# Gate scores as eight more product columns, and messages scaled in place, in a graph-attention plus routed-expert kernel

## The diff under test

Two edits are made together. First, the gate weights, with the mean over the 512 columns taken off, are multiplied into fcW, and set beside W1: the product of W1 gets eight more columns, and so does the product of fcW. The two scores are added, after a correction by the tile's own scale, and the second norm's scale is multiplied in at the end. Layer two no longer turns the normalised tile back or multiplies it. Its product is made in two halves (256 and 264 columns) that go round three banks, and the sums of the nodes' own shares move to another place in the order. Folding the gate weights into fcW is done in the last nine steps of the first stage. Second, ScalarE scales the gathered rows where they lie, drains and rounds them in a pass of their own, and VectorE subtracts in one pass of 1024 columns and one of 512.

```diff
+PARTS1 = [(0, THIRD), (THIRD, 2 * THIRD), (2 * THIRD, WIDE + EXPERTS)]
+PARTS3 = [(0, D // 2), (D // 2, D + EXPERTS)]
+LATE_STEP = COUNT_STEPS + 6
+FOLD_STEP = LATE_STEP + 3 * KH
...
# ScalarE, messages
+                    for m in range(HEADS):
+                        c = slice(m * HID, (m + 1) * HID)
+                        act.activation(near_h[:, g % 2, c], near_h[:, g % 2, c], ACT.Copy, scale=alpha_t[:, s, j * HEADS + m:j * HEADS + m + 1])
+                    for m in range(2):
+                        c = slice(m * HID, (m + 1) * HID)
+                        act.activation(near_q[:, g % 2, c], near_q[:, g % 2, c], ACT.Copy, scale=alpha_q[:, s, j, m:m + 1])
                     if g >= 1:
                         act.wait_ge(sums_done, g)
-                    for m in range(HEADS):
-                        c = slice(m * HID, (m + 1) * HID)
-                        done = act.activation(msg_hi[:, c], near_h[:, g % 2, c], ACT.Copy, scale=alpha_t[:, s, j * HEADS + m:j * HEADS + m + 1])
-                    done.then_inc(msg_hi_ready, 1)
...
+                    act.drain()
+                    act.activation(msg_hi[:], near_h[:, g % 2, :], ACT.Copy).then_inc(msg_hi_ready, 1)
+                    act.activation(msgq[:], near_q[:, g % 2, :], ACT.Copy).then_inc(msg_hi_ready, 1)
...
# TensorE, first stage
+                fold(t.n - FOLD_STEP)
...
+                for part, (first, end) in enumerate(PARTS1):
+                    cols, w = bank(3 * t.s + part)[:, 0:end - first], slice(first, end)
...
# TensorE, product of layer two
-                        pe.matmul(bank(0), one_rows[:], fcb_rows[:], start=True, stop=False)
-                    for k in range(part * KH // 2, (part + 1) * KH // 2):
...
+                    q, w = 2 * t + part, slice(*PARTS3[part])
+                    if q >= 3:
+                        pe.wait_ge(copied, 3 * NT + q - 2)
                     if part == 0:
...
+                        pe.wait_ge(own_read, NT + min(t + 2, NT))
+                    cols = bank(q % 3)[:, 0:w.stop - w.start]
+                    pe.matmul(cols, one_rows[:], fcb_rows[:, w], start=True, stop=False)
+                    for k in range(KH):
+                        a = slice(k * P, (k + 1) * P)
+                        pe.matmul(cols, act_hi[:, g % 2, a], fc_hi[:, k, w], start=False, stop=False)
+                        pe.matmul(cols, act_hi[:, g % 2, a], fc_lo[:, k, w], start=False, stop=False)
+                        mm = pe.matmul(cols, act_lo[:, g % 2, a], fc_hi[:, k, w], start=False, stop=(k == KH - 1))
+                    mm.then_inc(product_done, 1)
...
-                def gate_turn(t):
...
-                def gate_product(t):
...
# TensorE, order of a tile
                 for i in range(-6, NT + 3):
                     product(i, 0)
...
                     turn(i + 1)
+                    if n == 1:
+                        own_sums(i + 2)
...
                     product(i, 2 - n)
-                    gate_turn(i - 2)
-                    gate_product(i - 3)
                     sums(i + 2)
+                    if n == 0:
+                        own_sums(i + 2)
...
# VectorE, low_messages
-                    for m in range(HEADS):
-                        c = slice(m * HID, (m + 1) * HID)
-                        dve.scalar_tensor_tensor(msg_lo[:, c], near_h[:, g % 2, c], alpha_t[:, s, j * HEADS + m:j * HEADS + m + 1], msg_hi[:, c].bitcast(F32), ALU.mult, ALU.subtract)
+                    dve.tensor_tensor(msg_lo[:], near_h[:, g % 2, :], msg_hi[:].bitcast(F32), ALU.subtract)
...
# VectorE, residual
-                    dve.tensor_tensor(result[:, t % 2, 0:D], ps[0][:, 0:D], x_plus[:, t % 2, :], ALU.add).then_inc(copied, 1)
...
+                    if part == 1:
+                        dve.tensor_tensor(gates[:, t, :], bank(q % 3)[:, D // 2:D // 2 + EXPERTS], gate_base[:, t, :], ALU.add)
+                    dve.tensor_tensor(result[:, t % 2, c], bank(q % 3)[:, 0:D // 2], x_plus[:, t % 2, c], ALU.add).then_inc(copied, 1)
...
# VectorE, order of a tile
-                    residual(i - 1)
-                    own_shares(i + 1)
-                    terms(i - 1 - 3 * n)
+                    residual(i - 1, 1)
+                    if n == 0:
+                        own_shares(i + 1)
                     gather(i + 1)
                     spread_of(i - 1)
                     copy_out(i, 0)
+                    residual(i, 0)
                     low_messages(i + 2)
                     copy_out(i, 1)
                     low(i + 1)
+                    if n == 1:
+                        own_shares(i + 2)
                     scale_of(i - 1)
```

More of the change, by code:

```diff
@@ L60 @@
 REST = H - 2 * THIRD
+PARTS1 = [(0, THIRD), (THIRD, 2 * THIRD), (2 * THIRD, WIDE + EXPERTS)]
+PARTS2 = [(n * THIRD, (n + 1) * THIRD) for n in range(3)]
+PARTS3 = [(0, D // 2), (D // 2, D + EXPERTS)]
+LATE_STEP = COUNT_STEPS + 6
+FOLD_STEP = LATE_STEP + 3 * KH
+FOLDED = 360
 class Tile:
@@ L145, in gnn_ffn_kernel @@
         w2_lo = sbw("w2_lo", [P, KH, WIDE], F32R)
-        fc_hi = sbw("fc_hi", [P, KH * D], F32R)
-        fc_lo = sbw("fc_lo", [P, KH * D], F32R)
+        fc_hi = sbw("fc_hi", [P, KH, D + EXPERTS], F32R)
+        fc_lo = sbw("fc_lo", [P, KH, D + EXPERTS], F32R)
+        gate_c = sbw("gate_c", [P, KD, EXPERTS])
+        gate_base = sbw("gate_base", [P, NT, EXPERTS])
+        x_rstd = sbw("x_rstd", [P, NT])
+        ln_scale = sbw("ln_scale", [P, NT, 2])
         ix = sbw("ix", [P, 2, NT, 2], I32)
@@ L169, in sbe @@
             return early.enter_context(nc.sbuf_tensor(name, shape, dt))
-        w1_hi = sbe("w1_hi", [P, KD, WIDE], F32R)
-        w1_lo = sbe("w1_lo", [P, KD, WIDE], F32R)
+        w1_hi = sbe("w1_hi", [P, KD, WIDE + EXPERTS], F32R)
+        w1_lo = sbe("w1_lo", [P, KD, WIDE + EXPERTS], F32R)
+        gate_in = sbe("gate_in", [P, KD, EXPERTS])
+        gate_sum = sbe("gate_sum", [P, EXPERTS])
+        fcb_col = sbe("fcb_col", [P, KD])
+        g1_hi, g1_lo = (w[:, :, WIDE:WIDE + EXPERTS] for w in (w1_hi, w1_lo))
         wa_hi = [w[:, :, H:WIDE] for w in (w1_hi, w2_hi)]
@@ L177, in gnn_ffn_kernel @@
         att_cols = sbe("att_cols", [P, 2, KH])
-        att_rows_in = sbe("att_rows_in", [2 * KH, P])
+        fcb_wide = stage[:, 2, 0:D]
+        att_rows_in = sbe("att_rows_in", [2 * KH + KD, P])
         prod = sbe("prod", [P, H])
         wa_f = sbe("wa_f", [P, KH, 2 * HEADS])
-        e_src = sbe("e_src", [P, EC], I32)
         e_dst = sbe("e_dst", [P, EC], I32)
-        e_hi = sbe("e_hi", [P, EC])
         e_code = sbe("e_code", [P, EC])
         e_lo = sbe("e_lo", [P, EC])
[L186 to L189, removed]
         e_pos = sbe("e_pos", [P, EC], I32)
@@ L207, in gnn_ffn_kernel @@
         x_norm = sbe("x_norm", [P, 2, D])
+        e_hi, e_other, e_self = (x_norm[:, 0, n * EC:(n + 1) * EC] for n in range(3))
+        e_count = x_norm[:, 1, 0:EC]
+        e_tmp, e_src = (x_norm[:, 1, n * EC:(n + 1) * EC].bitcast(I32) for n in range(1, 3))
         ln_stats = sbe("ln_stats", [P, 2, 6])
@@ L233, in gnn_ffn_kernel @@
         wa_part = sem("wa_part")
+        gate_got = sem("gate_got")
+        gate_summed = sem("gate_summed")
+        fc_turned = sem("fc_turned")
+        fc_copied = sem("fc_copied")
+        fcb_spread = sem("fcb_spread")
         fill_done = sem("fill_done")
@@ L300, in gnn_ffn_kernel @@
         m_ix = sbg("m_ix", [P, 2], I32)
-        m_row = sbg("m_row", [P, P, 2], I32)
+        m_row = own[:, 1, HEADS * P:(HEADS + 2) * P].bitcast(I32).rearrange("p (e w) -> p e w", w=2)
         m_small = sbg("m_small", [P, 3])
@@ L323, in gnn_ffn_kernel @@
         ln2 = sbg("ln2", [P, 16])
-        ln_scale = sbg("ln_scale", [P, 2, 2])
-        xT = sbg("xT", [P, D])
-        m_diag = xT[:].rearrange("p (h e) -> p h e", h=HEADS)
+        m_diag = own[:, 1, 0:HEADS * P].rearrange("p (h e) -> p h e", h=HEADS)
         m_seen = x_plus[:, 1, :].rearrange("p (h e) -> p h e", h=HEADS)
-        gate_cols = sbg("gate_cols", [P, KD, EXPERTS])
         half_neg = sbg("half_neg", [P, 1])
@@ L516, in products_of, with by_node, folded @@
         def products_of(g):
-            return 3 * min(g, NT) + max(g - NT, 0)
+            return 3 * min(g, NT) + 2 * max(g - NT, 0)
+        def by_node(n, t):
+            return bank((1, (2 * t + 1) % 3)[n])[:, 512 - 2 * HEADS:512]
+        def folded(c):
+            return bank(3 * (c % 2))[:, FOLDED + c // 2 * EXPERTS:FOLDED + (c // 2 + 1) * EXPERTS]
         def sums_of(half):
@@ L790, in _ @@
             pool.wait_ge(wa_summed, 2 * KD)
-            pieces = [(fcW, fc_hi, fc_lo, k) for k in range(KH // 2)] + [(W2, w2_hi, w2_lo, k) for k in range(KH)]
+            pieces = [(W2, w2_hi, w2_lo, k) for k in range(KH)] + [(fcW, fc_hi, fc_lo, k) for k in range(KH // 2)]
             for n, (w, hi, lo, k) in enumerate(pieces):
-                to_hi, to_lo = (a[:, k, 0:H] if w is W2 else a[:, k * H:(k + 1) * H] for a in (hi, lo))
-                if w is W2 and k >= 2:
```

(156 more changed lines are left out.)

71 lines of the change are left out of this document (25 added, 46 removed).

## The program it belongs to

```python
def gat_conv(x, src, dst, W, att_src, att_dst, bias):
    h = (x @ W).reshape(N, HEADS, HID)
    e = leaky_relu(a_src[src] + a_dst[dst], 0.2)     # a_*: sums of h * att_*
    alpha = segment_softmax(e, dst)
    out = segment_sum(alpha[:, :, None] * h[src], dst)
    return out.reshape(N, HEADS * HID) + bias

h = relu(gat_conv(layernorm(x), ..., W1, ...))       # 10000 nodes, 512 -> 1024
h = relu(gat_conv(h, ..., W2, ...))                  # 1024 -> 1024
x = x + h @ fcW + fcb                                # 1024 -> 512
gates = layernorm(x) @ gate_w                        # 512 -> 8 experts
x = x + route(layernorm(x), sinkhorn(gates), experts)
```

## Where the time went without the edit

| | us |
|---|---|
| median of three runs | 3240.26 |
| lowest, highest | 3239.88, 3246.14 |
| the profiled execution, its time | 3243.26 |
| the profiled execution, its span | 3241.5 |
| TensorE busy | 2863.4 (88%) |
| VectorE busy | 2322.5 (72%) |
| ScalarE busy | 925.9 (29%) |
| GpSimd busy | 1453.1 (45%) |

### One profiled run, no edit

The page is one execution under the profiler, slowest core; times in us unless marked ns, Lnnn a source line. Parts: engine busy times, 40 slices in busy tenths (PEclk is TensorE's granted clock), DMA queues, the critical chain, the costliest instruction groups (busy, mean ns, idle before and its releaser), DMA issues.

```text
span 3241.5 us, 50400 instructions
## 1 busy us (share of the span) xinstructions
PE 2863.4 (88%) x17059; PEld 2579.5 (80%) x17060; DVE 2322.5 (72%) x6243; ACT 925.9 (29%) x1799; POOL 1453.1 (45%) x1473
## 2 busy tenths in 40 slices
PE   8999996699999999999995598999999997117998
PEld 8999996599999999999995477777777776116776
DVE  6787785777776677667663688888888885787662
ACT  2222221222222222222220234444444443202332
POOL 6762012753443443443113755566555521006776
PEclk9999998799999999999997699999999998558999
DMA  3344553244344343443431244555555553105787
GB/s 119 121 134 138 150 157 108 77 113 117 103 123 113 110 118 101 118 118 101 122 106 57 86 147 152 166 170 166 161 165 168 164 165 137 44 0 109 139 143 131
DMA packets 219746, 400.05 MB, mean 123 GB/s; under 512 B 95778, under 2 KB 96046, under 8 KB 219480
## 3 DMA queue, kind: packets, MB, share of 16 engines
q1 hardware_dynamic: 139080, 261.43, 25.7%
q0 software_dynamic: 80400, 135.28, 18.4%
HBM read 290.20 MB, written 145.82 MB: 135 GB/s over the span
## 4 chain that ended last, share of the span: by engine, by line
PE 67%; DVE 14%; issue 7%; POOL 6%; DVEq 4%; DMA 1%; ACT 1%; POOLq 0%; SPq 0%; ACTq 0%
PE ps L1219 10%; PE ps L1221 9%; PE ps L1220 9%; PE ps L1181 4%; PE ps L1183 4%; PE ps L1182 4%; PE ps L1244 3%; PE ps L1230 3%; PE ps L1231 3%; PE ps L1232 3%; PE ps L1278 2%; PE ps L1280 2%; PE ps L1279 2%; POOL src_att L815 2%; POOL dst_att L815 2%
## 5 line engine op out<-in xcount | busy, mean ns | idle before, releaser
L1219 PE MATMUL ps<-w_hi,act_hi 128*128 128x344 f32 x1896 | 623.7, 329 | 0.0
L1221 PE MATMUL ps<-w_hi,act_lo 128*128 128x344 f32 x1896 | 606.6, 320 | 0.0
L1220 PE MATMUL ps<-w_lo,act_hi 128*128 128x344 f32 x1896 | 606.0, 320 | 0.0
L815 POOL DMA_INDIRECT near_h<-h_rows,src_ok x158 | 161.9, 1024 | 581.7 <-DVEq L1803 542.8
L1003 ACT ACTIVATE msg_hi<-near_h,alpha_t 128x256 fp32r<-128x256 f32 x632 | 269.9, 497 | 419.8 <-PE ps L1287 398.1
L815 POOL DMA_INDIRECT src_att<-att_rows,src_ok x316 | 306.7, 971 | 169.1 <-issue 95.7
L1219 PEld LDWEIGHTS ps<-w_hi,act_hi 128*128 128x128 f32 x1896 | 357.3, 188 | 2.8
L815 POOL DMA_INDIRECT dst_att<-att_rows,dst_ok x316 | 317.9, 1006 | 88.7 <-issue 88.7
L1221 PEld LDWEIGHTS ps<-w_hi,act_lo 128*128 128x128 f32 x1896 | 357.1, 188 | 0.0
L1220 PEld LDWEIGHTS ps<-w_lo,act_hi 128*128 128x128 f32 x1896 | 357.0, 188 | 0.0
L1017 ACT ACTIVATE act_hi<-ps 128x1024 fp32r<-128x1024 f32 x158 | 162.0, 1025 | 673.6 <-PE ps L1244 669.8
(11 more groups left out here) (367 smaller groups left out, 6159.2 us busy)
## 6 DMA issues: line engine op xcount, KB each, us to landing
own<-h_rows SPq DMA_DIRECT2D x158, 512.0 KB
h_rows<-h_out SPq DMA_DIRECT2D x79, 512.0 KB, 2.9
h_rows<-result SPq DMA_DIRECT2D x79, 512.0 KB
x_in<-in_x_dram SPq DMA_DIRECT2D x78, 256.0 KB
x_plus<-in_x_dram SPq DMA_DIRECT2D x78, 256.0 KB, 3.4
out_dram<-result SPq DMA_DIRECT2D x78, 256.0 KB
xn_rows<-result SPq DMA_DIRECT2D x78, 256.0 KB
ew_raw<-in_L_ffn_experts_dram SPq DMA_DIRECT2D x8, 1024.0 KB, 13.1
```

The costliest lines, as they stand in the source:

```text
L815: pool.indirect_dma_start(out=to, out_offset=None, in_=rows_of, in_offset=bass.IndirectOffsetOnAxis(ap=index, axis=0), bounds_check=end, o ...
L1219: pe.matmul(cols, act_hi[:, g % 2, a], w2_hi[:, k, w], start=(k == 0), stop=False)
L1220: pe.matmul(cols, act_hi[:, g % 2, a], w2_lo[:, k, w], start=False, stop=False)
L1221: mm = pe.matmul(cols, act_lo[:, g % 2, a], w2_hi[:, k, w], start=False, stop=(k == KH - 1))
```

## A guess before measuring

TensorE was taken to bound layer two, with VectorE close behind. The sum was 3240 - 83 + 10 + 10, with 10 us more for softmax tiles, rounded to 3180, less a few for the tail: 3172 us, range 3130 to 3212.

## On the chip

Run time went up by 0.69%.

The changed kernel took 3266.05 us (median of 8 runs, 3252.01 to 3272.16), the kernel before 3240.59 us in the same session. The ratio is 1.0069, with a 95% interval of 1.0053 to 1.0085: slower by 0.7%, where 3172 us had been forecast. The profiled execution took 3272.16 us, the longest of the eight, with a span of 3270.4 us.

What follows compares the result with a forecast made beforehand.

Steps and rivals of the forecast that it cites:

- the folding of the gate weights: First stage: folding the gate weights was to cost some 6 us.
- The eight added columns of the first stage: First stage: eight columns more in 12 matmuls of every tile were to cost some 4 us.
- Layer one would not change: Layer one: TensorE is busy 200 of 200 us, so what VectorE saves is worth nothing; no difference expected.
- Layer two would win 83 us on TensorE: Layer two: about 1.05 us a tile saved on TensorE, 83 us over 79 tiles; some 10 us of it lost in waits.
- The 1.25 us of the two gate groups: Layer two: removing the turning back and the gate product frees TensorE of 0.43 and 0.82 us a tile.
- The halved product: Layer two: 24 pairs of 256 and 264 columns cost about 0.1 us more, a second bias matmul and its start another 0.1.
- the tiles that carry the softmax batches: Layer two: 10 us more of the gain was expected to be left in these tiles.
- its wait on the own shares: Layer two: VectorE was to lose this wait, helping it follow TensorE; no size given.
- a shorter tail: End of the kernel: a few us taken off the rounded sum of 3180 us, giving 3172 us.
- VectorE can follow because its passes get shorter: Layer two: four msg_lo passes of 1.66 us a tile become one 1024-column pass of 1.225 us, so VectorE keeps up.
- The strongest way to a slower time: Layer two: ScalarE's longer chain sets over 11.5 us a tile, TensorE idles, its clock falls; about 3280 us; slower overall 0.04.
- the matmuls of 256 and 264 columns kept the pace of the wider ones: Layer two: the halved product was assumed to stream at the pace of 512-column matmuls, which start 0.23 us apart.

## Review

### Why the prediction was wrong

The forecast was 3172 us, with a range of 3130 to 3212 us, and faster with a chance of 0.93. The kernel took 3266 us, 0.7% more than before.

**The step that failed: the folding of the gate weights was put at some 6 us.** This is the main cause of the measured outcome. The forecast counted the turnings and small products that the fold adds to TensorE, and not where ScalarE's copy between them stands. The nine steps of the first stage that hold the fold grew from 54.9 to 115.6 us. Its own work is at most 12.3 us of that, about double the estimate: with every fold product made one step after its copy (and the columns before it begun one step earlier to make room), the nine steps took 67.1 us, 12.3 more than before the change, and the whole kernel 3210.7 us. The other 48.4 us are a wait and what follows it. In each fold step TensorE turned a piece of fcW, and then stood until ScalarE had copied it, because ScalarE had a square root to do before the copy, and that waited for VectorE: 9.1 us the first time, when VectorE was still at other work, and 3.0 us in most steps after, 26.2 us in all. The remaining 22.2 us (60.7 less 12.3 less 26.2) went with the clock, which was granted at 0.78 over these steps, and at 1.00 both before the change and with the wait taken out but for 0.7 us; for the same work TensorE was busy 89.3 us, and 66.4 without the wait. With the copy ahead of the square root the wait was 1.1 us in most steps, the nine steps took 88.0 us and the kernel 3238.2 us: the loss goes with the wait.

**The eight added columns of the first stage, put at some 4 us: right in size.** Its plain tiles went from 6.13 to 6.16 us, 2 to 3 us over 79 tiles.

**Layer one would not change: right.** It took 1145.7 us, 1144.8 before, with TensorE busy for 200 of 200 us.

**Layer two would win 83 us on TensorE, less about 20 for waits and softmax tiles: right in kind, too large in size.** It won 34 us. The 1.25 us of the two gate groups did go. Two terms were mis-sized. The halved product was put at 0.2 us more a tile; with its second bias matmul (0.31 us, where it and its start had been put at 0.1) it took 6.59 us instead of 6.22, which is 0.37 us, and the sums of the own shares took 0.08 more in their new place. So a plain tile fell by 0.8 us (10.15 to 9.37), not by 1.05. And the tiles that carry the softmax batches, for which 10 us had been allowed in all, won little: over six rounds of eight tiles a round fell from 90.4 us on average to 87.0, by 3.3 us, where eight plain tiles would have won 6.4. TensorE waits in them, now for VectorE's gather (63.2 us from 1900 to 2720 us) where it had waited for the residual (47.4), and its clock falls (0.87 in one such tile of 12.97 us).

What exactly sets the length of such a tile was not isolated by a run. The forecast had VectorE lose its wait on the own shares, and it did (43.4 us in 43 waits over the same stretch). But a wait that the forecast did not have came in its place: VectorE now adds the first half of a tile's residual one step earlier, into a buffer from which the tile two before must have been stored, and it waited 48.9 us in 43 waits for that store, where it had not waited for one before. No run took this wait out, so its share in the gain that layer two lacks is open.

**The sum was also cut short by 15 us.** Its terms (3240 less 83, and 10 three times) give 3187 us; 7 were rounded away and 8 taken off for a shorter tail. What follows layer two took 514.3 us, 515.3 before.

**VectorE can follow because its passes get shorter: half shown.** The pass of 1024 columns took 1.22 us, as forecast from another pass of that size. On the kernel before, the new messages alone were worth nothing (3245.8 us, ratio 1.0004 with an interval of 0.9995 to 1.0014). Beside the gate change they were worth 18 us: with the old messages put back the kernel took 3284.3 us, and layer two 911.8 us instead of 894.1. The saving on VectorE counted only once TensorE's work had been cut. But VectorE did not follow altogether: TensorE's waits for it in layer two grew, as said above.

**The strongest way to a slower time that was named was the wrong one.** It had ScalarE's longer chain set layer two's pace at over 11.5 us a tile. Plain tiles took 9.4 us and the layer got shorter. The same thing, TensorE idle behind ScalarE with its clock falling, happened instead in the first stage, in the part that was costed as a few microseconds of small work.

### What to carry to other kernels

Work added to a full engine costs its own time only if everything it waits for is ready: when a small step goes from TensorE to ScalarE and back within one turn of a pipeline, read what stands ahead of it in ScalarE's order and what that waits for. Where a second buffer is there for the copy (here it was), use it one turn later; here two changed lines turned a loss of 0.7% into a gain of 1.0%. A wait on TensorE is to be priced with the clock: here 26.2 us of waits cost 48.4. And when a write moves forward in an engine's order, look at what must have left the buffer it goes into.

### What the runs showed of the hardware that was not expected

A wait of 1.09 us in each step, between the turnings and the small products, was enough here to bring TensorE's clock down. With ScalarE's copy for the fold moved ahead of its square root, a step of 10.35 us held one wait of 1.09 us and was granted a mean of 0.84, and 344-column products started every 0.29 us for part of it; without the wait (the copy used one step later) a step with the same work took 7.49 us at 1.00. The 10.3 us of waits in the nine steps with the fold came with another 10.6 us of lost clock (88.03 less 67.13 less 10.3), about as much again as the waits, and with the longer waits before that, of 3 us in most steps, the share was about the same (22.2 us on 26.2).

The Trainium skill, "TensorE: Matmul & The Clock Gate", section "HAM oscillation — how this bites in real kernels", describes such a pattern for a kernel whose matmuls of one round are shorter than the wait for the next transfer: the array falls back to half its clock in every round, so that the cost of the change is paid once a round. The traces here agree in that it was paid in every round, with 0.78 granted over nine steps with eight waits and 1.00 over nine with a single one of 0.7 us; but here the waits, 3.0 and 1.1 us in most steps, were shorter than the work between them.

One thing had been assumed and held: the matmuls of 256 and 264 columns kept the pace of the wider ones. After the change they start every 0.12 us, where 512 columns had started every 0.23 us.
